# A new table of planned begins in a transformer block of attention and experts

### What is the reference?

```python
# x, ctx: (8, 1024, 512) fp32; 16 heads of 32; 16 experts of 128, the best 4 of each token
def xattn(Q, K, V, ...):
    q, k, v = Q @ Wq + bq, K @ Wk + bk, V @ Wv + bv          # split into heads
    scores = jnp.einsum('bhqd,bhkd->bhqk', q, k) / jnp.sqrt(jnp.float32(D_K))
    rel = jnp.arange(S)[None, :] - jnp.arange(S)[:, None]
    win = (rel >= -WINDOW) & (rel <= WINDOW)                 # WINDOW = 128
    probs = jax.nn.softmax(jnp.where(win[None, None], scores, NEG), axis=-1)
    out = jnp.einsum('bhqk,bhkd->bhqd', probs, v)            # heads joined again
    return out @ Wo + bo

def ffn(x, expert_sel, keys, values, route_scale):
    sel_probs = jax.nn.sigmoid(jnp.einsum('btd,ed->bte', x, expert_sel))
    _, sel_index = jax.lax.top_k(sel_probs, K)               # K = 4, values normed to a sum of 1
    scores_all = jax.nn.relu(jnp.einsum('btd,edh->bteh', x, keys))
    values_all = jnp.einsum('bteh,ehv->btev', scores_all, values)
    ...                                                      # weighted sum of the selected experts

x = x + xattn(layernorm(x), ctx, ctx, ...)
x = x + ffn(layernorm(x), ...)
```

### What was edited?

Every number of the table TIMES is new, for all engines: each step has another planned begin, worked out from measured durations of the steps and delays of the hand-overs between engines. No step is added, taken out or given to another engine, and the orders within one kind (for instance that of the jobs, units or experts) stay as they were; how the kinds are merged differs. Steps of one kind stand in the table in the order of the kernel's lists: "job" begins with tc 0 to 3, "load_weight" is k-q-v-o from the first q half on, "hidden" has four numbers for an expert, "act_hi" one. Shown are the first lines of the kinds that matter; the others changed alike.

```diff
@@ the table TIMES @@
-        "job": (409, 455, 933, 983, 1232, 1325, 1416, 1507, 1597, 1688, 1779, 1894, 1940, 2033, 2124, 2286, 2471,
...
+        "job": (460, 504, 1040, 1084, 1314, 1408, 1503, 1597, 1691, 1785, 1880, 1972, 2015, 2109, 2204, 2298, 2462,
...
-        "score": (3872, 4300, 4745, 5239, 5885, 6304, 7354, 7884, 8601, 9008, 9633, 10227, 10780, 11232, 11777, 12208,
...
+        "score": (3823, 4110, 4451, 5156, 5508, 6557, 6922, 7526, 8151, 8704, 9100, 9494, 10227, 10711, 11045,
...
-        "turn": (4351, 4400, 4515, 4630, 4914, 4949, 5145, 5204, 5292, 5473, 5927, 5982, 6108, 6143, 6269, 6355, 6597,
...
+        "turn": (4183, 4206, 4418, 5090, 5113, 5229, 5263, 5354, 5404, 5465, 5564, 5598, 6480, 6514, 6995, 7218,
...
-        "pv": (6736, 6750, 7023, 7500, 8033, 8409, 8421, 9132, 9144, 9178, 10190, 10746, 11458, 11470, 11579, 12420,
-        12818, 13303, 13315, 13348, 13846, 14414, 14922, 15895, 15907, 17063, 17077, 17417, 17722, 17734, 18492,
-        19007, 20090, 20896, 20908, 21421, 21914, 22752, 23824, 23836),
+        "pv": (7402, 7448, 8005, 8072, 8118, 8901, 8947, 9272, 9339, 9757, 10786, 10832, 10899, 10966, 11012,
+        12581, 12627, 13338, 13404, 13450, 14193, 14215, 14261, 15249, 15316, 16367, 16389, 16543, 16789, 17537,
+        20256, 20278, 20324, 20391, 20458, 22507, 22529, 22575, 22642, 22709),
-        "load_weight": (987, 1492, 2958, 3305, 10222, 10264),
+        "load_weight": (1104, 1934, 2296, 3150, 9711, 9756),
-        "weight": (739, 1129, 2710, 2943, 5142, 5248, 13612, 13766),
+        "weight": (860, 1213, 2008, 2726, 5112, 5207, 12837, 13173),
-        "load_context": (320,),
+        "load_context": (1149,),
-        "load_rest": (400,),
+        "load_rest": (2116,),
-        "load_stack": (11419, 12706, 14873, 16812),
+        "load_stack": (10792, 12068, 14436, 15588),
-        "sel": (2215,),
+        "sel": (4068,),
-        "out": (15120, 15215, 15306, 15514, 15629, 15743, 16003, 16147, 16320, 16551, 16677, 16780, 24070, 24167,
-        24258, 24487, 24578, 24669, 24940, 25031, 25122, 25396, 25486, 25577),
+        "out": (14379, 14535, 14661, 14856, 14947, 15056, 15406, 15556, 15647, 15886, 15977, 16068, 23039, 23538,
+        23630, 23993, 24357, 24584, 25128, 25219, 25311, 26604, 26695, 26786),
-        "hidden": (18215, 18407, 18594, 18662, 18925, 19019, 19117, 19185, 19495, 19565, 19645, 19713, 20297, 20385,
-        20453, 20521, 21265, 21353, 21540, 21608, 22201, 22271, 22339, 22407, 22850, 22920, 22989, 23057, 23457,
...
+        "hidden": (17156, 17254, 17322, 17390, 17627, 17695, 17831, 17900, 18249, 18329, 18397, 18632, 19008,
+        19093, 19162, 19230, 19538, 19623, 19903, 19971, 20633, 20838, 21084, 21221, 21643, 21711, 21779, 21928,
...
-        "act_hi": (18763, 19289, 20098, 20977, 22001, 22587, 23293, 23999, 25769, 26406, 27300, 27885, 28434, 29047,
-        29534, 30083, 30633, 31182, 31732, 32282, 32831, 33444, 33930, 34480, 35030, 35579, 36129, 36678, 37228,
-        37778, 38327, 38877),
+        "act_hi": (17484, 18064, 18777, 19324, 20065, 21386, 22021, 22980, 23564, 24383, 25210, 25972, 26585,
+        27570, 28269, 28880, 29319, 29864, 30476, 30953, 31497, 32094, 32656, 33132, 33677, 34290, 34818, 35380,
+        35856, 36503, 36946, 37490),
-        "final": (30791, 30971, 31011, 31087, 39406, 39482, 39558, 39634),
+        "final": (31054, 33727, 37047, 37591, 37962, 38028, 38094, 38160),
-        "route": (18437, 18978, 19349, 27747, 28251, 28934),
+        "route": (17343, 17712, 17927, 29126, 29724, 29994),
...
```

More of the change, by code:

```diff
@@ L74 @@
-        11586, 12196, 12848, 13668, 14339, 15035),
-        "store": (1841, 2095, 2418, 3031, 4092, 4438, 4873, 5541, 11009, 11672, 14424, 15120),
-        "load_weight": (987, 1492, 2958, 3305, 10222, 10264),
-        "weight": (739, 1129, 2710, 2943, 5142, 5248, 13612, 13766),
-        "weight_lo": (853, 1243, 2824, 3056, 5268, 5361, 13737, 13942),
-        "load_context": (320,),
-        "load_rest": (400,),
-        "load_tokens": (5621, 5663),
-        "ln_stats": (1322, 1449, 1575, 1882, 6269, 6480, 6814, 7011),
@@ L83 @@
-        "ln_rstd": (1480, 1587, 1714, 2021, 6409, 6621, 6955, 7152),
-        "ln_apply": (1702, 1829, 2220, 2406, 6761, 7205, 7342, 7464),
-        "sel": (2215,),
-        "sel_split": (2274,),
-        "score": (3872, 4300, 4745, 5239, 5885, 6304, 7354, 7884, 8601, 9008, 9633, 10227, 10780, 11232, 11777, 12208,
[5 rows of a table removed]
-        "mask": (3955, 4080, 4130, 4180, 4441, 4507, 4572, 4638, 4861, 4927, 5063, 5128, 5390, 5529, 5600, 5744, 5988,
[8 rows of a table removed]
-        "exp": (4019, 4142, 4210, 4342, 4519, 4633, 4778, 4856, 4939, 5063, 5509, 5636, 5717, 5797, 5878, 5959, 6132,
[8 rows of a table removed]
@@ L111 @@
-        "invert": (4230, 4426, 4745, 5047, 5194, 5727, 5888, 6144, 6397, 6678, 7259, 7583, 7796, 7985, 8382, 8596,
[4 rows of a table removed]
-        "norm": (4258, 4306, 4453, 4501, 4772, 4831, 5075, 5133, 5221, 5280, 5756, 5815, 5918, 5976, 6173, 6232, 6464,
[8 rows of a table removed]
-        "turn": (4351, 4400, 4515, 4630, 4914, 4949, 5145, 5204, 5292, 5473, 5927, 5982, 6108, 6143, 6269, 6355, 6597,
[8 rows of a table removed]
-        "move": (4432, 4470, 4598, 4703, 4992, 5017, 5212, 5417, 5463, 5590, 6039, 6086, 6202, 6213, 6388, 6504, 6853,
[8 rows of a table removed]
-        "load_stack": (11419, 12706, 14873, 16812),
[3 rows of a table removed]
@@ L147 @@
-        "o_hi": (8161, 9334, 11726, 13459, 16903, 17860, 21043, 23922),
-        "o_lo": (8256, 9418, 11793, 13599, 16983, 17951, 21134, 23989),
-        "load_res": (14076, 22231),
-        "raw": (13603, 13643, 13683, 13723, 15302, 15528, 15835, 19041, 19198, 19568, 20416, 20545, 21119, 21248,
[4 rows of a table removed]
-        "split": (15008, 15071, 15132, 18826, 18986, 19353, 20201, 20264, 20851, 20914, 21938, 22163, 22701, 22764,
[4 rows of a table removed]
-        "split_lo": (15161, 15386, 15693, 18899, 19057, 19426, 20274, 20404, 20977, 21107, 22011, 22236, 22774, 23033,
[4 rows of a table removed]
@@ L178 @@
-        37778, 38327, 38877),
-        "act_lo": (18844, 19414, 20217, 21065, 22120, 22709, 23377, 24134, 25877, 26499, 27451, 28031, 28563, 29130,
-        29680, 30229, 30779, 31328, 31878, 32428, 32977, 33527, 34076, 34626, 35176, 35725, 36275, 36824, 37374,
-        37924, 38473, 39023),
-        "value": (19253, 19335, 19836, 19998, 20102, 20229, 20590, 20741, 20809, 21059, 21127, 21764, 21844, 22050,
[8 rows of a table removed]
-        "add": (19483, 19610, 19956, 20141, 20351, 20426, 20690, 20914, 20989, 21483, 21624, 21864, 21992, 22189,
[8 rows of a table removed]
@@ L200 @@
-        "final": (30791, 30971, 31011, 31087, 39406, 39482, 39558, 39634),
-        "res_bias": (14722, 14853, 15031, 15516, 22904, 23211, 23340, 23470),
-        "out_evac": (15431, 15877, 16469, 16912, 24381, 24792, 25245, 25730),
[6 rows of a table removed]
-        "logits": (17906, 26923),
-        "logits_evac": (18213, 27229),
-        "logits_turn": (18321, 27338),
-        "logits_sum": (18360, 27440),
-        "router_exp": (18401, 27491),
-        "route": (18437, 18978, 19349, 27747, 28251, 28934),
+        "job": (460, 504, 1040, 1084, 1314, 1408, 1503, 1597, 1691, 1785, 1880, 1972, 2015, 2109, 2204, 2298, 2462,
[5 rows of a table added]
@@ new lines @@
+        "round": (537, 585, 1117, 1165, 1620, 1902, 1960, 2103, 2321, 2379, 2539, 2821, 2879, 2927, 3278, 3336,
+        3384, 3648, 4097, 4441, 4860, 5339, 7951, 8650, 8983, 9250, 9472, 9711, 10173, 10928, 13268, 14115),
+        "evac": (601, 1090, 1181, 1240, 1754, 1975, 2238, 2344, 2404, 2470, 2603, 2894, 2960, 3020, 3351, 3417,
+        3477, 3721, 4170, 4652, 5062, 5806, 5937, 6220, 6502, 6935, 7392, 8024, 8768, 9087, 9314, 9552, 9785,
+        10257, 11001, 11470, 11984, 12706, 13341, 14296),
@@ new lines @@
+        "store": (1834, 2056, 2484, 2974, 4251, 4732, 5142, 5887, 10338, 11082, 13421, 14376),
+        "load_weight": (1104, 1934, 2296, 3150, 9711, 9756),
+        "weight": (860, 1213, 2008, 2726, 5112, 5207, 12837, 13173),
+        "weight_lo": (970, 1620, 2118, 2836, 5485, 5485, 13407, 13699),
+        "load_context": (1149,),
+        "load_rest": (2116,),
+        "load_tokens": (5631, 5676),
+        "ln_stats": (1350, 1451, 1552, 1653, 6085, 6280, 6389, 7041),
+        "ln_rstd": (1465, 1566, 1921, 1975, 6463, 6517, 8486, 8540),
@@ new lines @@
+        "ln_apply": (1820, 1866, 2042, 2298, 6995, 7142, 8580, 8625),
+        "sel": (4068,),
+        "sel_split": (4126,),
+        "score": (3823, 4110, 4451, 5156, 5508, 6557, 6922, 7526, 8151, 8704, 9100, 9494, 10227, 10711, 11045,
[5 rows of a table added]
+        "mask": (3898, 3932, 3966, 4000, 4237, 4292, 4339, 4387, 4543, 4604, 4718, 4766, 5248, 5295, 5390, 5438,
[8 rows of a table added]
+        "exp": (3949, 3998, 4048, 4155, 4301, 4529, 4589, 4650, 4710, 4800, 4918, 4979, 5561, 5621, 5681, 5778,
[8 rows of a table added]
```

(31 more changed lines are left out.)

### Where does the old version spend its time?

The page is one execution under the profiler, slowest core; times in us unless marked ns, Lnnn a source line. Parts: engine busy times, 40 slices in busy tenths (PEclk is TensorE's granted clock), DMA queues, the critical chain, the costliest instruction groups (busy, mean ns, idle before and its releaser), DMA issues.

```text
span 408.3 us, 7050 instructions; the slowest of 8 cores (403.1 to 408.3 us)
## 1 busy us (share of the span) xinstructions
PE 389.8 (95%) x2238; PEld 298.4 (73%) x2238; DVE 273.6 (67%) x706; ACT 206.2 (50%) x505; POOL 182.1 (45%) x229
## 2 busy tenths in 40 slices
PE   7999979999799998999999999999999999999996
PEld 5767757676566766776777777887888888888884
DVE  2744585766667776778886845586976655556665
ACT  3434695376778778677776744023233333332320
POOL 2402174342343546954456576232554445445530
PEclk9998999999899999999999999999999999999999
DMA  8963324000139855934113151112333633333302
GB/s 207 234 166 118 128 100 136 1 2 2 35 121 196 199 154 166 249 93 84 51 28 98 33 180 53 51 35 70 108 100 94 191 103 104 104 97 86 101 0 103
DMA packets 38451, 42.69 MB, mean 105 GB/s; under 512 B 3328, under 2 KB 23808, under 8 KB 38416
## 3 DMA queue, kind: packets, MB, share of 16 engines
q1 hardware_dynamic: 37552, 40.68, 35.9%
q10 hardware_dynamic: 864, 1.57, 1.0%
HBM read 34.90 MB, written 6.82 MB: 102 GB/s over the span
## 4 chain that ended last, share of the span: by engine, by line
PE 82%; DMA 5%; SPq 3%; DVE 2%; ACT 2%; issue 2%; POOL 1%; DVEq 0%; ACTq 0%; POOLq 0%
PE bank L1143 22%; PE bank L1168 21%; PE bank L1066 9%; PE bank L1009 7%; PE bank L1018 6%; PE bank L1105 6%; PE bank L1086 5%; DMA raw_weight<-L_xattn_Wq_dram 3%; PE bank L1050 3%; PE bank L1031 2%; DMA x<-x_dram 2%; SPq L540 1%; PE bank L1123 1%; SPq L551 1%; SPq L572 1%
## 5 line engine op out<-in xcount | busy, mean ns | idle before, releaser
L947 DVE SCALAR_TENSOR_TENSOR x<-bank,gates,x 128x512 f32<-128x512 f32 x128 | 90.8, 745 | 52.1 <-PE bank L1168 51.5
L669 POOL TENSOR_SCALAR probs<-probs,row_inv 128x384 f32<-128x384 f32 (+1 forms) x128 | 71.4, 571 | 84.4 <-DVE row_inv L860 84.1
L732 ACT ACTIVATE probs<-neg_scores,neg_max 128x384 f32<-128x384 f32 (+1 forms) x128 | 75.0, 591 | 10.3 <-DVE neg_max L851 10.3
L851 DVE CUSTOM_DVE_ANT_0 neg_scores<-bank,window 128x384 f32<-128x384 f32 (+1 forms) x128 | 63.8, 516 | 12.0 <-PE bank L1050 7.7
L687 POOL TENSOR_TENSOR values_lo<-raw_expert,values_hi 128x512 fp32r<-128x512 f32 x32 | 41.3, 1290 | 45.0 <-ACT values_hi L770 45.0
L1066 PE MATMUL bank<-ident,probs 128*128 128x128 f32 x352 | 55.7, 281 | 3.6 <-POOL probs L669 2.6
L687 POOL TENSOR_TENSOR keys_lo<-raw_expert,keys_hi 128x512 fp32r<-128x512 f32 x32 | 41.4, 1293 | 39.1 <-ACT keys_hi L770 39.1
L514 ACT COPY probs_t<-bank 128x384 f32<-128x384 f32 (+1 forms) x94 | 40.4, 455 | 36.3 <-PE bank L1066 34.0
L1066 PEld LDWEIGHTS bank<-ident,probs 128*128 128x128 f32 x352 | 41.6, 143 | 18.8 <-issue 11.2
L778 ACT ACTIVATE active_hi<-bank 128x512 fp32r<-128x512 f32 x32 | 19.1, 598 | 64.1 <-PE bank L1143 44.0
L1168 PE MATMUL bank<-values_hi,active_hi 128*128 128x512 f32 x128 | 51.2, 400 | 0.1
(11 more groups left out here) (122 smaller groups left out, 657.9 us busy)
## 6 DMA issues: line engine op xcount, KB each, us to landing
raw_expert<-L_ffn_keys_dram SPq DMA_DIRECT2D x32, 256.0 KB, 2.9
raw_expert<-L_ffn_values_dram SPq DMA_DIRECT2D x32, 256.0 KB, 2.7
stack_k<-k_scratch SPq DMA_DIRECT2D x12, 320.0 KB, 7.3
stack_q<-q_scratch SPq DMA_DIRECT2D x12, 256.0 KB, 4.8
c_in<-ctx_dram SPq DMA_DIRECT2D x4, 512.0 KB, 8.6
x_in<-x_dram SPq DMA_DIRECT2D x4, 512.0 KB, 8.5
k_scratch<-k_stage SPq DMA_DIRECT2D x4, 512.0 KB, 3.2
q_scratch<-q_stage SPq DMA_DIRECT2D x4, 512.0 KB, 7.6
```

What stands on the lines that cost most here:

```text
L669: pool.tensor_scalar(p, p, row_inv[:, u % RING:u % RING + 1], 1.0, ALU.mult, ALU.mult).then_inc(normed, 1)
L732: act.activation(probs[:, u % RING, lo:hi], neg_scores[:, u % NSM, lo:hi], ACT.Exp, bias=neg_max[:, u % RING:u % RING + 1], scale=-1.0, ac ...
L851: dve.tensor_tensor_reduce(out=neg_scores[:, u % NSM, lo:hi], in0=bank[score_ring(u)][:, lo:hi], in1=window[:, lo:hi], scale=-SCALE, scala ...
L947: dve.scalar_tensor_tensor(out=x2[blk][:, t, :], in0=bank[value_ring(n * TB + t)][:], scalar=gates[:, blk, t, e:e + 1], in1=x2[blk][:, t, ...
```

### How fast was the old version?

| what | us |
|---|---|
| median of 3 runs (lowest, highest) | 408.13 (406.53, 408.49) |
| the profiled execution, its own time | 410.37 |
| span of its slowest core, from the first to the last instruction | 408.3 |
| spans of the 8 cores | 403.1 to 408.3 |
| PE, DVE, ACT, POOL busy in that span | 389.8, 273.6, 206.2, 182.1 |

### What was predicted before the run?

The prediction took TensorE to set the time, with waiting ahead of the expert stretch to win: 408.1 - 12.8 (plans) + 3 (hand-overs) - 0.5 (first Wq load) = 397.8 us, 8 times in 10 between 389 and 408 us.

### Did it help?

New time over old: 0.9574, so faster.

| what | before | after |
|---|---|---|
| median, us (lowest, highest) | 408.16 (406.53, 408.49) | 390.38 (389.5, 391.67) |
| ratio, 95% interval | | 0.9574 (0.9537 to 0.9611) |
| slowest core's span, us | 408.3 (core 1) | 388.6 (core 7) |
| spans of the 8 cores, us | 403.1 to 408.3 | 386.6 to 388.6 |
| TensorE busy / idle in that span, us | 389.8 / 18.5 | 379.5 / 9.1 |

What follows compares the result with a forecast made beforehand.

Steps and rivals of the forecast that it cites:

- what can't shrink: Last stretch of pure expert work on TensorE: 90 matmuls in 20 us, which reordering the in-order queues can't shorten.
- where the waiting lies: TensorE ahead of the expert stretch: 2.0 and 3.4 us idle at 20 to 40 and 100 to 120 us, clock 0.91.
- the give-back: Hand-overs between engines that fall worse on the chip than planned: 3 us taken off the 12.8 us offer.
- 12.8 us from the two plans: First expert's active_hi: planned at 187.6 us in the old table, 174.8 in the new, taken as the offer.
- the start: Load of the first Wq half, at 15.1 us behind the context, now goes first: saves TensorE 0.5 us.
- The counter-case: pv steps in blocks of three to five delay the next stack's moves, costing the 12.8 us and 3 more: 411 us.

### Why was the prediction right, and too small?

The time came out at 390.4 us against 397.8 predicted, inside the range of 389 to 408, and on the predicted side. The gain was 17.8 us where 10.3 were forecast.

**The cause.** The kernel is bound by TensorE's in-order queue, and the new table sets the queues of all engines so that TensorE seldom meets a step whose input isn't there. Between the two profiled executions, 19.7 us apart, TensorE's idle time fell by 9.4 us (18.5 to 9.1), of which waits for other engines and loads make up 9.0 (14.2 to 5.2). Three falls to half clock behind idle stretches went, 4.9 us by an estimate from the granted clocks. What is left of the sum, 5.4 us, is put down to gaps that the modelled matmul ends hide, and wasn't measured by itself. The work didn't change: 2238 matmuls in both, and weight loads took 298.4 and 299.6 us. The experiments bear out that it is the order along the whole way up to the experts and among them: with the new order up to 56, 100, 143 and 172 us and the old one behind, the time was 0.3, 2.1, 2.1 and 3.4% lower, against 4.3% with all of it. With one piece alone it was slower: +0.8% with the early loads alone, and +0.8% with three transposes moved on TensorE alone.

**Right: what can't shrink.** The prediction held that the expert stretch stays as it is, whatever the tables plan. TensorE issued 90 matmuls in 20 us there in both, and first and last expert came earlier by nearly the same (20.4 and 19.8 us on the slowest cores, 18.0 and 17.1 by the medians of the eight).

**Right: where the waiting lies.** It named the idle time and the low clock between 20 and 40 and between 100 and 120 us. Both went: 17.99 to 20.00 us and 16.62 to 20.00 us busy, the clock from 0.91 to 1.00. It said that gaps may also hide in the busy column, and the 5.4 us left over fit that. Its sum had no term of its own for the half clock.

**The step that failed: the give-back.** The prediction took 12.8 us from the two plans and gave back 3 us for hand-overs worse than planned. But the plan of before was itself late by 10.0 us at the first expert: planned for 187.6, run at 197.6. The new plan was late by 2.4 us: 174.8 and 177.2. So where the prediction gave 3 us back, the slowest core won 7.6 us beyond the plans at the first expert (20.4 - 12.8). By the medians of the eight cores the lags were 6.5 and 1.3 us, and 5.2 us were won beyond the plans. The waits and falls of the clock that went are time that the old order lost against its plan, and the prediction used that lag only as a sign of where the time goes. That the new table is kept better because its durations and delays are truer is an explanation that no run tested.

**Mis-sized: the start.** It gave 0.5 us to the earlier Wq load. On the slowest core the last Wk matmul came 2.4 us earlier (54.3 to 51.9 us), in the median of the cores 1.0. The Wq wait of 2.0 us and the half clock behind it were on the slowest core of the profiled execution of before (one other core waited 1.5 us, without a fall of the clock). That core ended 3.6 us behind the median of the cores (398.1 to 394.5 at its last hidden), and in after 1.0. Part of that is this one execution: over 25 other runs of before the slowest core ended 2.4 us behind the cores' median, and each of the eight was the slowest in some run; over the four of after it was 1.3 us. So about 1 us of the 17.8 is a smaller spread of the cores. How much of the earlier start is due to the load's own place stays open, since in the run with the loads moved alone TensorE met a step that had to move with them, and waited 2.8 us there.

**The counter-case didn't come.** It feared that pv steps (the products of probabilities and V) in blocks hold up the moves of the next stack. In after all of TensorE's waits for moves of probabilities sum to 0.4 us.

**What the experiments changed.** The theory behind them held that TensorE's waits add up, each with its own price. That was wrong. Two waits for the evacuations of x (2.7 us on one core) went when three transposes were moved, 3.9 us of waits for masks, moved probabilities and the next evacuation came, and the kernel took 0.8% longer. The old order behind a cut at 143 us lost 7.2 us of the 14.0 already won by the medians; on the slowest core GpSimd's queue had residual and expert steps ahead of a norm of 0.47 us, and TensorE's clock fell behind the wait. With the new order up to 172 us, 3.8 us were still missing at the last transpose of probabilities. The new order of the experts among the attention of block 1 accounts for 1.8 us of the whole gain (56.6 to 54.8 us for that stretch), and with the old order behind a new beginning the stretch took 58.2 us. Which engine's queue contributes how much wasn't separated.

### What carries over to other kernels?

Set the plan's times against the trace at a few milestones. Where the chip runs late against the plan (by 10.0 us here, and by 2.4 with the new table), that lag is time that another order may win, and not a reason to give back. Change the orders of all engines' queues together, from one model: in both runs here that moved one piece alone, the kernel took 0.8% longer. Read TensorE's headroom from weight loads or matmuls per window beside the busy column, and look at the granted clock behind each idle stretch.

### What did the runs show of the hardware?

The first 512-column matmul behind a group of transposes starts 0.32 us ahead of the next one, where its followers are 0.23 us apart (before, V job between turns):

```profile
137.86 0.82 PE L1066 MATMUL bank<-ident,probs 128*128 128x128 f32 x6
138.43 0.48 PE L1018 MATMUL bank<-wv_hi,c_t_hi 128*128 128x512 f32 x1
138.75 0.40 PE L1018 MATMUL bank<-wv_lo,c_t_hi 128*128 128x512 f32 x1
138.99 0.39 PE L1018 MATMUL bank<-wv_hi,c_t_lo 128*128 128x512 f32 x1
```

So mixing turns into a job costs about 0.09 us at each change back. How much of the hidden 5.4 us this is wasn't measured.
